# One DRAM region for each transfer, four loads in place of six, and other cuts of the first two pairs

## What was changed

Each load has a DRAM tensor of its own, and the output is one flat region in which each piece's block follows the one before. The first load ("head") holds pair 0's A and W and the first 4 groups of B. Of the four loads, SyncE issues the head and the 3 pairs after pair 0, ScalarE the other 12 groups of B and the other 12 pairs. Pair 0 is cut into pieces of 4 and 12 groups, pair 1 into two of 8 as before; the projection groups are 1, 3, 4 and 8 pairs.

```diff
-    AW_LOADS = (range(0, 3), range(3, 8), range(8, PAIRS))
-    GROUPS = (range(0, 1), range(1, 3), range(3, 8), range(8, PAIRS))
-    GROUP_LOAD = (0, 0, 1, 2)
-    B_PARTS = (range(0, 4), range(4, 8), range(8, G))
-    PIECES = [B_PARTS, (range(0, G // 2), range(G // 2, G))] + [(range(0, G),)] * (PAIRS - 2)
-    ORDER = [(j, gs) for j in range(PAIRS) for gs in PIECES[j]]
+G = 16
+HEAD_G = 4
+PAIRS = 16
+ROWS = 64
+PIECES = ([(0, 0, HEAD_G), (0, HEAD_G, G), (1, 0, G // 2), (1, G // 2, G)]
+          + [(j, 0, G) for j in range(2, PAIRS)])
+GROUPS = (range(0, 1), range(1, 4), range(4, 8), range(8, 16))
+def piece_spans():
+    spans, at = [], 0
+    for _, g0, g1 in PIECES:
+        spans.append((at, at + 2 * (g1 - g0) * E))
+        at = spans[-1][1]
+    return spans
...
         @block.sync
         def _(sp):
-            load_aw(sp, 0)
-            load_b(sp, 1)
-            load_aw(sp, 1)
-            for n, (j, gs) in enumerate(ORDER):
-                columns = slice(gs.start * E, gs.stop * E)
+            in_head = AW + HEAD_G * E
+            sp.dma_start(head_sb[:, 0:in_head], head[:, :]).then_inc(head_loaded, 16)
+            sp.dma_start(aw_sb[:, 0:NEAR, :], aw_near[:, :, :]).then_inc(aw_near_loaded, 16)
+            for n, (a, z) in enumerate(SPANS):
                 sp.wait_ge(products_ready, n + 1)
-                sp.dma_start(out[j, :, :, columns], products[:, j, :, columns]).then_inc(stored, 16)
-            sp.wait_ge(stored, 16 * len(ORDER))
+                place = out[a * P:z * P].rearrange("(p c) -> p c", p=P)
+                sp.dma_start(place, products[:, a:z]).then_inc(stored, 16)
+            sp.wait_ge(stored, 16 * len(PIECES))
 
         @block.scalar
         def _(act):
-            load_b(act, 0)
-            load_b(act, 2)
-            load_aw(act, 2)
+            in_head = AW + HEAD_G * E
+            act.dma_start(head_sb[:, in_head:], b_rest[:, :]).then_inc(b_rest_loaded, 16)
+            act.dma_start(aw_sb[:, NEAR:, :], aw_far[:, :, :]).then_inc(aw_far_loaded, 16)
...
-                pe.wait_ge(aw_loaded[GROUP_LOAD[q]], 16)
+                if q == 0:
+                    pe.wait_ge(head_loaded, 16)
+                elif q == 1:
+                    pe.wait_ge(aw_near_loaded, 16)
+                elif q == 2:
+                    pe.wait_ge(aw_far_loaded, 16)
...
                 nc.vector.tensor_tensor(
-                    products[:, GROUPS[q][k], :, columns].rearrange("p h (g e) -> p h g e", e=E),
-                    proj.to_broadcast([P, 2, len(gs), E]), b.to_broadcast([P, 2, len(gs), E]),
+                    products[:, a:z].rearrange("p (h g e) -> p h g e", h=2, e=E),
+                    proj.to_broadcast(shape), b.to_broadcast(shape),
                     ALU.mult).then_inc(products_ready, 1)
...
-                        if j == 0:
-                            dve.wait_ge(b_loaded[i], 16)
-                        multiply(q, k, gs)
+                        if n == 0:
+                            dve.wait_ge(head_loaded, 16)
+                        elif n == 1:
+                            dve.wait_ge(b_rest_loaded, 16)
+                        multiply(n, q, k)
```

More of the change, by code:

```diff
@@ L96, in _ @@
                         rows = slice(h * E, (h + 1) * E)
-                        for half in range(HALVES):
+                        if j == 0:
+                            a, w = head_sb[rows, 0:ROWS], head_sb[rows, ROWS:AW]
+                        else:
+                            a, w = aw_sb[rows, j - 1, 0:ROWS], aw_sb[rows, j - 1, ROWS:AW]
+                        for half in range(P // ROWS):
                             last = nc.tensor.matmul(
                                 ps_proj[half * ROWS:(half + 1) * ROWS, q, h, k * E:(k + 1) * E],
-                                aw[rows, j, 0:ROWS], aw[rows, j, ROWS:ROWS + E], start=True, stop=True)
+                                a, w, start=True, stop=True)
                 last.then_inc(proj_ready, 1)
@@ L117, in _ @@
                 for k, j in enumerate(pairs):
-                    for i, gs in enumerate(PIECES[j]):
-                        if j == 0:
-                            dve.wait_ge(b_loaded[i], 16)
-                        multiply(q, k, gs)
+                    while n < len(PIECES) and PIECES[n][0] == j:
+                        if n == 0:
[3 more added lines that the diff above has]
+                        multiply(n, q, k)
+                        n += 1
 def kernel(r_inputs_A, r_inputs_B, L0_rec_W):
@@ L129 @@
     A, B, W = np.asarray(r_inputs_A), np.asarray(r_inputs_B), np.asarray(L0_rec_W)
-    batch, F, E = A.shape
-    rows, pairs = batch // CORES, F // 2
-    halves = P // rows
-    G = F // halves
+    batch, F, _ = A.shape
+    near = len(GROUPS[1])
+    spans = piece_spans()
     nc = bacc.Bacc("TRN2", target_bir_lowering=False, num_devices=CORES)
-    AW_dram = nc.dram_tensor("AW", (P, pairs, rows + E), F32, kind="ExternalInput").ap()
-    B_dram = nc.dram_tensor("B", (P, G * E), F32, kind="ExternalInput").ap()
@@ L143 @@
+    aw_far = nc.dram_tensor("aw_far", (P, PAIRS - 1 - near, ROWS + E), F32, kind="ExternalInput").ap()
+    out = nc.dram_tensor("products", (P * spans[-1][1],), F32, kind="ExternalOutput").ap()
+    projected_pairwise_products(nc, head, b_rest, aw_near, aw_far, out)
+    W_cols = W.reshape(PAIRS, 2, E, E).transpose(1, 3, 0, 2).reshape(P, PAIRS, E)
     arrays = []
     for c in range(CORES):
-        A_core, B_core = A[c * rows:(c + 1) * rows], B[c * rows:(c + 1) * rows]
-        A_cols = A_core.reshape(rows, pairs, 2, E).transpose(2, 3, 1, 0).reshape(P, pairs, rows)
@@ L147 @@
-        arrays.append({"AW": np.ascontiguousarray(np.concatenate([A_cols, W_cols], axis=2)),
-                       "B": np.ascontiguousarray(B_core.reshape(rows, halves, G * E).transpose(1, 0, 2)
-                                                 .reshape(P, G * E))})
-    results = run_bass_kernel_spmd(nc, arrays, core_ids=list(range(CORES))).results
-    return np.concatenate([r["products"].reshape(pairs, halves, rows, 2, G, E).transpose(2, 0, 3, 1, 4, 5)
-                           .reshape(rows, F * F, E) for r in results], axis=0)
+        A_core, B_core = A[c * ROWS:(c + 1) * ROWS], B[c * ROWS:(c + 1) * ROWS]
@@ new lines @@
+        A_cols = A_core.reshape(ROWS, PAIRS, 2, E).transpose(2, 3, 1, 0).reshape(P, PAIRS, ROWS)
+        AW = np.concatenate([A_cols, W_cols], axis=2)
+        B_rows = B_core.reshape(ROWS, 2, G * E).transpose(1, 0, 2).reshape(P, G * E)
+        arrays.append({
+            "head": np.ascontiguousarray(np.concatenate([AW[:, 0], B_rows[:, :HEAD_G * E]], axis=1)),
+            "b_rest": np.ascontiguousarray(B_rows[:, HEAD_G * E:]),
+            "aw_near": np.ascontiguousarray(AW[:, 1:1 + near]),
+            "aw_far": np.ascontiguousarray(AW[:, 1 + near:])})
@@ new lines @@
+    results = run_bass_kernel_spmd(nc, arrays, core_ids=list(range(CORES))).results
+    y = np.empty((CORES, ROWS, PAIRS, 2, 2, G, E), dtype=np.float32)
+    for c, r in enumerate(results):
+        flat = np.asarray(r["products"]).reshape(-1)
+        for (j, g0, g1), (a, z) in zip(PIECES, spans):
+            y[c, :, j, :, :, g0:g1] = (flat[a * P:z * P].reshape(2, ROWS, 2, g1 - g0, E)
+                                       .transpose(1, 2, 0, 3, 4))
+    return y.reshape(batch, F * F, E)
```

37 lines of the change are left out of this document (21 added, 16 removed).

## The computation

```python
# A, B: (512, 32, 64) f32; W: (32, 64, 64) f32
proj = jnp.einsum('bfe,fde->bfd', A, W)
p = proj[:, :, None, :] * B[:, None, :, :]      # (512, 32, 32, 64)
return p.reshape(512, 32 * 32, 64)
```

## Where the time went without the edit

| | |
|---|---|
| time, median of 3 runs | 63.3 us (63.24 to 63.83) |
| span of the profiled execution, slowest core (5) | 62.7 us |
| spans of the eight cores | 58.7 to 62.7 us |
| VectorE busy | 35.5 us, 19 products |
| one product: 512, 1024, 2048 elements a partition | 692, 1213, 2277 ns |
| TensorE busy | 4.0 us |
| written to HBM, mean rate over the span | 16.78 MB, 293 GB/s read and written |
| issue to landing: stores of 256 KB, 512 KB, 1 MB | 3.6, 7.4, 15.1 us |

### One profiled run, no edit

One profiled execution on the slowest core, in us unless ns is written; L12 is line 12 of the kernel. 1 busy time (PEld: TensorE's weight loads), 2 busy tenths in 40 slices (PEclk: granted clock), 3 DMA queues, 4 the chain that ended last, 5 costly groups with the idle time before them and its releaser, 6 DMA issues.

```text
span 62.7 us, 329 instructions; the slowest of 8 cores (58.7 to 62.7 us)
## 1 busy us (share of the span) xinstructions
PE 4.0 (6%) x128; PEld 3.6 (6%) x128; DVE 35.5 (57%) x19; POOL 0.2 (0%) x4
## 2 busy tenths in 40 slices
PE   0000502970000000000000000000000000000000
PEld 0000402960000000000000000000000000000000
DVE  0000299999999999999999999994000000000000
POOL 1000000000000000000000000000000000000000
DMA  0699829999999999999999999999999999999920
GB/s 0 128 175 247 346 95 319 274 189 170 246 277 299 355 355 350 340 371 350 334 334 376 355 329 345 371 360 340 350 371 350 334 340 350 381 355 355 366 120 10
DMA packets 4241, 18.37 MB, mean 293 GB/s; under 512 B 400, under 2 KB 1296, under 8 KB 2448
## 3 DMA queue, kind: packets, MB, share of 16 engines
q1 hardware_dynamic: 3808, 17.43, 87.2%
q10 hardware_dynamic: 432, 0.92, 4.5%
HBM read 1.57 MB, written 16.78 MB: 293 GB/s over the span
## 4 chain that ended last, share of the span: by engine, by line
DVE 53%; DMA 11%; DVEq 4%; issue 0%
DVE products_sb L110 53%; DMA b_sb<-B 11%; DVEq L44 4%; DVEq L120 0%
## 5 line engine op out<-in xcount | busy, mean ns | idle before, releaser
L110 DVE TENSOR_TENSOR products_sb<-ps_proj,b_sb 128x2048 f32<-128x2048 f32 (+2 forms) x19 | 35.5, 1942 | 7.5 <-DMA b_sb<-B 7.5
L98 PE MATMUL ps_proj<-aw 64*64 64x64 f32 x128 | 4.0, 314 | 9.7 <-DMA aw<-AW 9.7
L98 PEld LDWEIGHTS ps_proj<-aw 64*64 64x64 f32 x128 | 3.6, 220 | 9.9 <-DMA aw<-AW 9.9
L135 POOL MEMSET const-bfloat16-1.0<- 128x1 bf16 x1 | 0.1, 101 | 0.0
L135 POOL MEMSET const-uint8-127<- 128x1 uint8 x1 | 0.1, 101 | 0.0
L135 POOL MEMSET const-float32-0.0<- 128x1 f32 x1 | 0.1, 98 | 0.2 <-issue 0.2
L135 POOL MEMSET const-float32-1.0<- 128x1 f32 x1 | 0.1, 98 | 0.0
## 6 DMA issues: line engine op xcount, KB each, us to landing
products<-products_sb SPq DMA_DIRECT2D x14, 1024.0 KB, 15.1
products<-products_sb SPq DMA_DIRECT2D x3, 512.0 KB, 7.4
aw<-AW ACTq DMA_DIRECT2D x1, 512.0 KB, 9.1
products<-products_sb SPq DMA_DIRECT2D x2, 256.0 KB, 3.6
aw<-AW SPq DMA_DIRECT2D x1, 320.0 KB, 9.0
b_sb<-B ACTq DMA_DIRECT2D x1, 256.0 KB, 7.2
aw<-AW SPq DMA_DIRECT2D x1, 192.0 KB, 5.9
b_sb<-B ACTq DMA_DIRECT2D x1, 128.0 KB, 6.6
```

The source lines that it names most:

```text
L98: last = nc.tensor.matmul(ps_proj[half * ROWS:(half + 1) * ROWS, q, h, k * E:(k + 1) * E], aw[rows, j, 0:ROWS], aw[rows, j, ROWS:ROWS + E] ...
L110: nc.vector.tensor_tensor(products[:, GROUPS[q][k], :, columns].rearrange("p h (g e) -> p h g e", e=E), proj.to_broadcast([P, 2, len(gs), ...
L135: nc = bacc.Bacc("TRN2", target_bir_lowering=False, num_devices=CORES)
```

## A guess before measuring

The prediction took the stores to set the end, at 349 GB/s. From 63.3 us it subtracted 1.5 us for the slow stretch and let earlier start and added idling cancel, giving 61.8 us, range 60.0 to 63.6 us.

## On the chip

The edit saved 3.9% of the run time.

| | before | after |
|---|---|---|
| time, median | 63.42 us (63.24 to 63.83, 4 runs) | 60.84 us (60.67 to 61.27, 4 runs) |
| ratio, 95% interval | | 0.961 (0.954 to 0.967) |
| spans of the eight cores, profiled execution | 58.7 to 62.7 us | 56.3 to 59.0 us (its own time 60.85) |
| mean DMA rate from 0 to 20 us, mean of the eight cores | 240 GB/s | 292 GB/s |
| first product starts, by core | 4.6 to 8.2 us | 4.9 to 7.4 us |

The kernel is 2.6 us faster. The span of the profiled execution fell by 3.7 us, so that execution of before was a long one.

A forecast was written before the change was run, and what follows sets the result against it.

The forecast's parts named there:

- The stores set the end.: From 24 to 40 us the DMA engines are always busy at 349 GB/s; that stretch stays as it is.
- A slow stretch from 12 to 18 us costs 2.3 us, and 1.5 of them come back.: Stores of cut pairs 0 and 1, at 210, 169 and 270 GB/s, lose 2.3 us; the change regains about 1.5 us.
- the strongest rival to the forecast: 12 to 18 us: contention among eight cores keeps the dip, longer second piece idles a microsecond; 64.2 us; slower given 0.16.
- It is slow because the first rows are short.: Cut pairs' DRAM rows of 1 or 2 KB, counted as two thirds of the dip's loss, become 2, 6 and 4 KB.
- An earlier first product and the idle time behind the first store cancel.: At the start, a 192 KB head load brings 0.5 to 1 us; about a microsecond of engine idling offsets it.
- the one foretold: After the loads, the 12-group product takes about 1.75 us, the first store drains in 0.7 us; engines idle about a microsecond.

## Looking back

### Why the prediction missed part of the gain

The forecast was 61.8 us, 1.5 us faster; measured were 60.84 us, 2.6 us faster. Point by point:

- *The stores set the end.* Right. From 24 to 40 us the slowest core moved 349 GB/s before and 351 after with all DMA engines busy, so what counts is how much has been moved by then: from 0 to 20 us the mean of the eight cores rose from 240 to 292 GB/s. That is 20 us x 52 GB/s = 1.04 MB more, or 3.0 us at 350 GB/s; the medians differ by 2.6 us, and the execution profiled of before was a long one.
- *A slow stretch from 12 to 18 us costs 2.3 us, and 1.5 of them come back.* This is the term of the sum that came out too small, as far as the traces show. The stretch did not stay slow, as the strongest rival to the forecast had it: from 12 to 18 us the eight cores moved 216 to 362 GB/s before and 335 to 375 after. By the runs the output layout alone, which closes the holes and leaves the six loads, gave 1.4 us (0.7 to 2.1), and rows of the old length laid end to end gave 1.9 us (1.4 to 2.3). With the four loads alone the traces give 2.0 us, by the working in the last point.
- *It is slow because the first rows are short.* Wrong; the forecast took this as two thirds of the cause. With rows of 1 and 2 KB laid end to end the stretch ran at 354 to 377 GB/s on cores 0 and 1, and the ratio was 0.971. With the four loads, short rows and holes together, 2 KB packets took 86 to 88 ns, where the kernel before took 106 to 188 ns. At 87 ns, 16 engines move 16 x 2048 B / 87 ns = 377 GB/s. The Trainium skill, "DMA: Bandwidth & Descriptors", section Specifications, asks for at least 512 B in a transfer for line rate. These runs agree: 2 KB is enough. So the longer rows, for which the 1.5 us were counted, are not what gave the gain, and that the forecast came so near is in part luck.
- *An earlier first product and the idle time behind the first store cancel.* Both are there, and on the slowest cores of one chip they about cancel. The first product moved from 8.0 us in the kernel before to 6.9 us with the four loads alone. From 0 to 20 us the core moved 227 GB/s before and 261 GB/s with the loads: 0.68 MB more, worth 1.9 us at 351 GB/s, while its span fell by 2.2 us (62.1 to 59.9). Of the 0.68 MB, 0.20 MB fall between 12 and 18 us (228, 255 and 339 GB/s against 169, 353 and 398), 0.13 MB between 18 and 20 us (327 against 393), and so 0.35 MB, 1.0 us, before 12 us. Against that, the DMA share from 12 to 14 us was 0.48: the engines stood for 1.0 us, in which they would have moved 0.37 MB at 353 GB/s. What is left for the faster stores is 0.68 - 0.35 + 0.37 = 0.70 MB, or 2.0 us (an estimate, from one execution of each kernel). This idle time has another cause than the one foretold: VectorE waits for the load of pairs 1 to 3, with pair 0 cut as before. The one foretold is there in the changed kernel too: while the product of 12 groups runs, the share from 9 to 10 us is 0.40 on its slowest core.

So of the 1.1 us by which the forecast gain fell short, some 0.5 us lies in the slow stretch; for the rest no step is shown.

The main cause of the outcome is the four loads: put alone into the kernel before, with the projection groups that go with them, they give a ratio of 0.963 (0.958 to 0.967), and the whole change on the same chip 0.961 (0.953 to 0.969). They remove the slow stretch and bring the first products forward. The output layout, put alone into the kernel before, gives 0.978 and removes the same slow stretch (2 KB packets of 85 to 90 ns); beside the four loads it has nothing left to remove. So the two halves of the change overlap and do not add.

What stays open is why four loads remove the slow stretch. It was seen only with six loads and holes in the output: in four profiles of such kernels 2 KB packets took 122 ns or more on seven, three, eight and eight of the eight cores. In two profiles of four loads with holes, 15 of 16 cores stood at 86 to 88 ns and one at 106 ns. Six loads from regions of their own still had it, so the places that are read are not enough. A pause of VectorE between pair 0 and pair 1, in which the cut stores of pair 0 could drain, is a weak candidate: with four loads it lasted 0.4 to 1.9 us on those 16 cores, the core with 0.4 us also had packets of 88 ns, and in the repeat of the kernel before five cores ran at 88 to 96 ns without any such pause. Not tried were another number of loads with all else kept, and fewer cores, which would show whether the cores disturb each other; where each output lay in DRAM is not on record.

### What to carry to other kernels

Where a profile shows DMA engines fully busy at a fraction of their later rate, read the time of single packets on every core before blaming their size: packets of 2 KB took 88 ns on one core and 144 ns on another in one execution. When two parts of a change aim at the same slow stretch, run each alone; their gains need not add. And where the end is set by a store stream that runs at a fixed rate, count the bytes moved by the time it settles: each 0.35 MB is a microsecond.

### What the runs showed that was not expected

A core stores faster at its end when its neighbour is done, by the look of it. In the changed kernel core 7 had finished by 54 us, while core 6 still stored (each core's times run from its own first instruction):

```profile
core 6: us, PE busy (x) PEld busy (x) DVE busy (x) POOL busy (x), PEclk, DMA share, GB/s
...
54.00:56.00 2.00, 0.00 (x0) 0.00 (x0) 0.00 (x0) 0.00 (x0) 1.00 1.00 422
...
core 7: us, PE busy (x) PEld busy (x) DVE busy (x) POOL busy (x), PEclk, DMA share, GB/s
...
54.00:56.00 2.00, 0.00 (x0) 0.00 (x0) 0.00 (x0) 0.00 (x0) 1.00 0.07 29
```

Core 6 goes from 351 to 422 GB/s. The Trainium skill, "HBM Reference", section Specifications (TRN2), has two cores share some 716 GB/s, about 358 GB/s each; the trace agrees with 351 and 353 GB/s on cores 6 and 7 from 24 to 40 us. It does not hold for every stretch: from 16 to 18 us core 6 moved 426 and core 7 406 GB/s, each above that share and above the 349 GB/s that the forecast took as the stores' full rate. As the two clocks have no common start, whether these stretches overlapped is not shown.

The slow stretch comes and goes with the execution: in one profile of the kernel before, one core of eight was nearly clear of it, in another five. Its packets were of the size and order of those that ran at full rate on the other cores.
